# Early loads in quarters, the order of two loads, one scale operation, and evictions split over two tiles

## What was changed

W tiles 0 and 1 and x tile 0 are loaded in quarters of their columns, one quarter behind each turn of h from step G - 18 to G - 7. The load of the first y tile is issued ahead of that of x tile 1, and that of W tile 3 behind the quantising of x tile 0. The row scale `asc` is computed by an operation with one tensor operand and a scalar of each row. From x tile 3 to W tile 7, VectorE and ScalarE evict the second half of one tile and then the first half of the next, in place of both halves of one tile; outputs and squares are put elsewhere in this order. The counts that are waited for on x and W semaphores follow the quarters.

```diff
+            def load_early(k, c):
+                cols = slice(c * D // 4, (c + 1) * D // 4)
+                if k < 2:
+                    sp.dma_start(out=Wn[k][:, cols], in_=W_in[k * 128 : (k + 1) * 128, cols]).then_inc(l_W[k], 16)
+                else:
+                    sp.dma_start(out=xe[0][:, cols], in_=x_own[0:128, cols]).then_inc(l_xe[0], 16)
...
-                if g == G - 14:
+                if g == G - 18:
 
                     sp.wait_ge(a_ln, 2 * NT)
                     ...
-                    for b in range(2):
-                        sp.dma_start(out=Wn[b][:], in_=W_in[b * 128 : (b + 1) * 128, :]).then_inc(l_W[b], 16)
-                    sp.dma_start(out=xe[0], in_=x_own[0:128, :]).then_inc(l_xe[0], 16)
+                if G - 18 <= g < G - 6:
+
+                    load_early(*divmod(g - (G - 18), 4))
...
-            load_x(1)
             sp.wait_ge(l_yst[0], 16 * (NT // 2))
             sp.wait_ge(l_yst[1], 16 * (NT // 2))
             load_y(0)
+            load_x(1)
             load_y(1)
...
-                if b + 2 < NB and b not in (2, 3):
+                if b + 2 < NB and b not in (1, 2, 3):
                     load_W(b + 2)
...
             quant_x(0)
+            load_W(3)
             evac_W(1, 1)
...
             scale_rows(0)
+            evac_q(2, 1)
             for tt in range(3, 8):
                 quant_x(tt)
                 if tt in (4, 5):
                     load_W(tt)
-                evac_q(tt - 1, 1)
+                evac_q(tt - 1, 3)
+                evac_q(tt, 1)
                 if tt < 7:
                     row_scale(tt + 1)
-                evac_q(tt - 1, 3)
                 if tt >= 4:
                     square_r(tt - 4)
             quant_W(4)
-            evac_q(7, 1)
             evac_q(7, 3)
-            square_r(4)
-            for b in range(5, 9):
+            evac_W(4, 1)
+            for b in range(5, 8):
                 quant_W(b)
-                evac_W(b - 1, 1)
                 evac_W(b - 1, 3)
-                if b < 8:
-                    square_r(b)
+                evac_W(b, 1)
+                square_r(b - 1)
+            quant_W(8)
+            evac_W(7, 3)
             scale_rows(1)
+            square_r(7)
...
-                nc.vector.scalar_tensor_tensor(asc[:, tt : tt + 1], damax[:, tt : tt + 1], 1.0 / 127.0,
-                                               drstd[:, tt : tt + 1], OP.mult, OP.mult).then_inc(v_asc, 1)
+                v.tensor_scalar(asc[:, tt : tt + 1], damax[:, tt : tt + 1], drstd[:, tt : tt + 1], 1.0 / 127.0,
+                                OP.mult, OP.mult).then_inc(v_asc, 1)
...
             evac_W(3, 2)
+            evac_q(2, 0)
             for tt in range(3, 8):
                 absmax_d(tt)
-                evac_q(tt - 1, 0)
+                evac_q(tt - 1, 2)
+                act_scale(tt - 1)
                 if tt < 7:
                     add_y(tt + 1)
                 else:
                     absmax_W(5)
-                evac_q(tt - 1, 2)
-                act_scale(tt - 1)
+                evac_q(tt, 0)
                 if tt >= 4:
                     ffn_out(tt - 4)
                 if tt == 6:
                     absmax_W(4)
-            evac_q(7, 0)
             evac_q(7, 2)
             act_scale(7)
+            evac_W(4, 0)
             ffn_out(4)
-            for b in range(4, 7):
+            absmax_W(6)
+            for b in range(5, 8):
+                evac_W(b - 1, 2)
                 evac_W(b, 0)
-                absmax_W(b + 2)
-                evac_W(b, 2)
-                ffn_out(b + 1)
-            evac_W(7, 0)
+                ffn_out(b)
+                if b < 7:
+                    absmax_W(b + 2)
             evac_W(7, 2)
```

More of the change, by code:

```diff
@@ L1111, in add_y @@
             def add_y(tt):
-                v.wait_ge(l_xe[tt % 2], 16 * (tt // 2 + 1))
+                v.wait_ge(l_xe[tt % 2], 16 * (tt // 2 + (1 if tt % 2 else 4)))
                 v.wait_ge(l_ye, 16 * (tt + 1))
@@ L1128, in act_scale @@
                 v.wait_ge(a_rs, 2 * tt + 2)
-                nc.vector.scalar_tensor_tensor(asc[:, tt : tt + 1], damax[:, tt : tt + 1], 1.0 / 127.0,
-                                               drstd[:, tt : tt + 1], OP.mult, OP.mult).then_inc(v_asc, 1)
+                v.tensor_scalar(asc[:, tt : tt + 1], damax[:, tt : tt + 1], drstd[:, tt : tt + 1], 1.0 / 127.0,
+                                OP.mult, OP.mult).then_inc(v_asc, 1)
             def absmax_W(b):
-                v.wait_ge(l_W[b % 2], 16 * (b // 2 + 1))
+                v.wait_ge(l_W[b % 2], 16 * (b // 2 + 4))
                 v.reduce_max(wamax[:, b : b + 1], Wn[b % 2][:], axis=AX.X,
```

## The program it belongs to

```python
def attn(x, A_log, D, x_proj_w, dt_proj_w, dt_proj_b):
    A = -jnp.exp(A_log)
    xp = jnp.einsum('bld,rd->blr', x, x_proj_w)
    dt_in, B, C = ...
    dt = jax.nn.softplus(jnp.einsum('blr,dr->bld', dt_in, dt_proj_w) + dt_proj_b)
    # h = exp(dt A) * h + dt B x ;  y = sum over states of h C
    h0 = ...
    _, ys = jax.lax.scan(step, h0, (dA, dBx, C))
    return jnp.moveaxis(ys, 0, 1) + D * x

def ffn(input_act, weight):                       # weight 4096 x 4096
    w_scale = jnp.max(jnp.abs(weight), axis=-1, keepdims=True) / 127.0
    w_q = jnp.round(weight / w_scale).astype(jnp.int8)
    a_scale = jnp.max(jnp.abs(input_act), axis=-1, keepdims=True) / 127.0
    x_q = jnp.round(input_act / a_scale).astype(jnp.int8)
    acc = jnp.matmul(x_q.astype(jnp.int32), w_q.T.astype(jnp.int32))
    return (acc.astype(jnp.float32) * a_scale * w_scale.T[None, :, :]).astype(jnp.float16)

x = layernorm(x + attn(x, ...))
x = layernorm(x + ffn(x, weight))
```

## Baseline

| | before |
|---|---|
| time, median of 3 runs | 2416.34 us (2416.12 to 2417.45) |
| the profiled execution: its time | 2415.65 us |
| the profiled execution: span of its slowest core (of 8: 2398.7 to 2414.1) | 2414.1 us |
| TensorE (PE) busy | 1584.0 us, 66% |
| VectorE (DVE) busy | 1950.4 us, 81% |
| ScalarE (ACT) busy | 1603.7 us, 66% |
| GpSimd (POOL) busy | 1438.8 us, 60% |
| moved by DMA | 466.58 MB, mean 193 GB/s |

### Its profile

How to read it: one execution, slowest core, us unless ns; L and a number is a source line. 1 busy time by engine, 2 the same in 40 slices (tenths; PEclk the granted TensorE clock), 3 DMA queues, 4 the chain that set the end, 5 groups by cost and what they waited for, 6 DMA issues and landing times.

```text
span 2414.1 us, 48167 instructions; the slowest of 8 cores (2398.7 to 2414.1 us)
## 1 busy us (share of the span) xinstructions
PE 1584.0 (66%) x16304; PEld 1175.4 (49%) x16304; DVE 1950.4 (81%) x1439; ACT 1603.7 (66%) x1603; POOL 1438.8 (60%) x733
## 2 busy tenths in 40 slices
PE   4624666666666666666666666664246699999991
PEld 1214555555556556565555565554123355555540
DVE  1279999999999999999999999997588456555533
ACT  2256888888888888888888888873465444444410
POOL 0016899889889988988988988971122112222220
PEclk9956887777786776778778767786558899999996
DMA  9947999999999999999999999997564556666489
GB/s 313 328 109 138 182 177 174 183 168 181 178 175 179 178 178 165 179 177 177 177 177 179 178 181 176 173 160 172 192 237 157 205 184 226 223 214 210 172 262 334
DMA packets 962951, 466.58 MB, mean 193 GB/s; under 512 B 918036, under 2 KB 926356, under 8 KB 950040
## 3 DMA queue, kind: packets, MB, share of 16 engines
q1 hardware_dynamic: 957240, 383.82, 78.6%
q10 hardware_dynamic: 5472, 79.69, 9.4%
HBM read 205.42 MB, written 39.85 MB: 102 GB/s over the span
## 4 chain that ended last, share of the span: by engine, by line
PE 34%; DVE 26%; issue 16%; DMA 12%; SPq 4%; ACT 4%; POOL 3%; DVEq 1%; ACTq 0%; POOLq 0%
DVE hr L1079 20%; PE ps_F L674 16%; PE ps_I L562 7%; DMA xld<-xT 4%; DMA hT<-hr 3%; PE ps_y L596 3%; PE ps_y L587 2%; PE ps_T L656 2%; DMA ye<-yT_st 2%; SPq L345 2%; DVE slab L1114 1%; POOL wr L1303 1%; SPq L351 1%; DVE dD L1051 1%; PE ps_c L526 1%
## 5 line engine op out<-in xcount | busy, mean ns | idle before, releaser
L1079 DVE TENSOR_TENSOR_SCAN hr<-dAr,carry,ps_I 128x1024 bf16<-128x1024 bf16 x384 | 871.7, 2321 | 21.4 <-PE ps_I L562 21.2
L1303 POOL TENSOR_TENSOR wr<-Er,up 128x1024 bf16<-128x1024 bf16 x367 | 775.9, 2125 | 156.8 <-ACT Er L795 153.4
L804 ACT ACTIVATE dAr<-dto,A_sb 128x1024 bf16<-128x1024 f32 x512 | 585.9, 1145 | 209.4 <-DVE hr L1079 203.3
L562 PE MATMUL ps_I<-diagB,uT 128*128 128x128 bf16 x4096 | 413.9, 261 | 398.4 <-DVE hr L1079 392.7
L562 PEld LDWEIGHTS ps_I<-diagB,uT 128*128 128x128 bf16 x4096 | 332.3, 119 | 471.1 <-issue 467.9
L674 PE MATMUL ps_F<-slab,xqT 128*128 128x512 bf16 x2048 | 465.3, 386 | 0.0
L795 ACT ACTIVATE Er<-dtp,A_sb 128x1024 bf16<-128x1024 f32 x384 | 436.7, 1138 | 15.2 <-DVE wr L1035 9.1
L1314 POOL TENSOR_TENSOR gz<-hr,Crep 128x1024 bf16<-128x1024 bf16 x128 | 272.0, 2125 | 98.7 <-DVE hr L1079 98.7
L596 PE MATMUL ps_y<-hT,diagC 128*128 128x128 bf16 x3072 | 293.8, 256 | 54.5 <-DMA hT<-hr 54.0
L1079 DVE TENSOR_TENSOR_SCAN hr<-dAr,carryZ,ps_I 128x1024 bf16<-128x1024 bf16 x128 | 300.0, 2344 | 23.5 <-PE ps_I L562 17.3
L674 PEld LDWEIGHTS ps_F<-slab,xqT 128*128 128x128 bf16 x2048 | 201.7, 100 | 236.2 <-issue 16.8
(11 more groups left out here) (93 smaller groups left out, 1997.3 us busy)
## 6 DMA issues: line engine op xcount, KB each, us to landing
Wn<-W ACTq DMA_DIRECT2D x30, 2048.0 KB, 9.0
xld<-xT SPq DMA_DIRECT2D x32, 1024.0 KB, 10.7
xp<-xT SPq DMA_DIRECT2D x32, 512.0 KB, 5.3
xo<-xT SPq DMA_DIRECT2D x32, 512.0 KB, 5.0
slab<-x_own SPq DMA_DIRECT2D x8, 2048.0 KB, 10.1
dch<-x_own SPq DMA_DIRECT2D x64, 256.0 KB, 4.8
r_st<-dch SPq DMA_DIRECT2D x56, 256.0 KB, 5.5
yT_st<-yTs SPq DMA_DIRECT2D x32, 256.0 KB, 3.0
```

The source lines that it names most:

```text
L562: mm = pe.matmul(ps[:, c * 128 : (c + 1) * 128], uT[i % 2][:, c * 128 : (c + 1) * 128], diagB[:, o : o + 128], start=True, stop=True)
L804: act.activation(dAr[g % 4][:], dto[i % 3][:], AF.Exp, scale=A_sb[:, g : g + 1]).then_inc(a_dA, 1)
L1079: nc.vector.tensor_tensor_scan(hr[g % 5][:], dAr[g % 4][:], ps_I[place[("O", g)] % 2][:], first, OP.mult, OP.add).then_inc(v_O, 1)
L1303: g_.tensor_tensor(wr[k % 4][:], Er[k % 3][:], up[i % 2][:], OP.mult).then_inc(g_w, 1)
```

## Forecast, written ahead of the run

From about 1630 to 1932 us no engine is full; order and waits bound the kernel. Terms of 11, 12, 4 and 20 us sum to 47 us, giving 2369 us, expected between 2352 and 2389 us.

## Timing with the edit

New time over old: 0.9832, so faster.

The changed kernel took 2374.0, 2376.8 and 2377.6 us where the kernel before took 2416.34 us; a run of 2432.2 us, in which one die ran slower than the other, is left out. The ratio to the kernel before is 0.9832 with a 95% interval of 0.981 to 0.9855, which is 40.6 us less (2416.34 times 0.0168).

What follows compares the result with a forecast made beforehand.

Steps and rivals of the forecast that it cites:

- The way to slower that was feared: Last eighteen scan steps: quarters choke turns of h, scan loses 45 us, time about 2428 us; chance of slower 0.03.
- The scan: Scan's end: twelve quarters over twelve steps, begun four steps sooner, let turns of h through; about 11 us won.
- The first y: First addition of y: its load, ahead of x and with one W tile put off, lands sooner; about 12 us won.
- The scale: 128x1 scale on VectorE: 3.30 us becomes short, though VectorE would mostly wait for GpSimd or y anyway; about 4 us.
- The evictions: W tiles 4 to 7: split evictions break the 13.62 us loop, TensorE leaves 9 to 11 us a turn; about 20 us.

## Looking back

### Why the prediction was right, and where its terms were off

The kernel became 40.6 us faster because three separate waits between the scan and the second slab were shortened, and what was won there reached the end: 17.5 us in the stretch of W tiles 4 to 7, 13.1 us at the first addition of y, and 10.8 us in the scan. The prediction named these three and the scale, and added 20, 12, 11 and 4 us to 47; the time of 2376.8 us lies 8 us above the predicted 2369 and inside the range of 2352 to 2389. Two of the four terms stand on their mechanism, one was too large, and one came out near its size for another reason than the one given. The way to slower that was feared, quarters that choke the turns of h, did not come: the scan lost 2.8 us and not 45.

- **The scan, predicted 11 us, measured 10.8.** The step was that a block of loads holds up the next turn of h and that quarters let it through, leaving 2 or 3 us. The idle time before the scans fell from a mean of 13.6 to 2.8 us. With the quarters alone the kernel took 0.9951 of the time before; with the same quarters and the same early start, but as one block, a scan stood still for 11.9 to 16.0 us again and the kernel was 12.6 us slower than with the turns between them. So the turns between the loads are what spares the scan, and neither the cutting nor the earlier start; whether by their place in the queue or by the slower pace of the loads is open.
- **The first y, predicted 12 us, measured 13.1.** The step was that y was queued behind an x tile and shared the engines with two W tiles. VectorE's wait fell from 18.31 to 3.69 us. Of the two means that the change has, the order of x and y on the queue does it: with W tile 3 loaded early again, the first addition came no later (12.9 to 15.0 us after the scan), while with the quarters alone, where x stayed ahead of y, VectorE waited 14.3 to 18.4 us, although y left ahead of W tile 2 and W tile 3 followed just as late. But the order of y and x does not bring the whole win by itself: with this part run alone, the load of W tile 2 overtook y on four cores of eight, and there only about half of it came (21.5 to 22.8 us after the scan, against 15.7 to 16.1 on the others and a median of 27.2 before). With the early loads begun four steps sooner, as quarters or as one block, y left in time on every core; the prediction did not see that this part leans on the first.
- **The scale, predicted 4 us, measured none that can be told.** The step was that the scale would become short and that VectorE would then mostly wait for GpSimd or for y anyway. The operation did fall from 3.30 to 0.20 us, but the 4 us that were still kept have no wait behind them, and the term was mis-sized: VectorE waited 3.19 us for the same centring, or 5.60 us for a y tile. With the old operation put back in the changed kernel the ratio was 0.9829 against 0.9832. Two scales of eight were short before, and the new order of evictions alone made four more short (0.15 us); the stretch from the first addition of y to the maximum of x tile 7, where nearly all of them lie, then took a median of 139.0 us, against 139.3 before and 138.5 in the changed kernel. What the new operation would win in the old order was not run.
- **The evictions, predicted 20 us, measured 17.5.** That the loop through product, output and square would be broken was right, and with the new order alone the stretch fell from a median of 89.2 to 72.7 us. The step that failed is what was said to remain. The prediction let TensorE's two halves and their transposes set 9 to 11 us a tile; the pace of 10.0 and 10.9 us a tile fits, but that is luck, for the chain shows another limit: quantise (3.6 us), load of the W tile after next into the buffer just freed (7.62 and 8.67 us), its maximum (4.43 us), and 4 to 5 us of evictions, transposes and a square, once for every two tiles, since there are two buffers. The chains of four other cores show the same loop, with W loads of 8.2 to 10.1 us. TensorE is no fuller in this stretch than it was. The windows view tells it (start and end, length, then busy time of PE, PEld, DVE, ACT and POOL, then TensorE's clock, the DMA share and GB/s), of the slowest core before:

```profile
1851.00:1932.00 81.00, 57.25 (x352) 31.51 (x351) 39.36 (x53) 37.97 (x29) 11.06 (x12) 0.84 0.47 165
```

and of the slowest core after:

```profile
1824.00:1886.00 62.00, 44.60 (x311) 25.78 (x310) 40.02 (x49) 36.61 (x29) 9.69 (x11) 0.86 0.59 192
```

TensorE was busy for 57.25 of 81 us before and for 44.60 of 62 after, 71 and 72%; the DMA share rose from 0.47 to 0.59. The next thing to shorten there would be the wait for W, not TensorE.

One more 1.3 us was lost behind the first output of slab 1, inside the spread between cores. The three parts run alone (evictions, quarters, y ahead) won 14, 12 and 9 us, 35 together. The 6 us that are missing to 40.6 fit the first addition of y, which came a median of 18.8 us after the scan with y ahead alone and 14.1 us in the changed kernel; but the intervals of the ratios are about as wide as these 6 us, so this is argued and not shown.

### What to carry to other kernels

A large load issued in a queue that also feeds a running loop is paid by the first transfer behind it: cut it, and put the loop's own transfers between the pieces; cutting and starting sooner, without them, did not spare the loop here. Where a loop in the chain of waits goes through several engines, moving one engine's wait to the next round breaks it; before a gain is put on it, follow the remaining chain through the buffers that are filled again, for the limit behind it may be a load. The order of two loads can hang on when others before them were begun: look at it on every core, not on the slowest alone. Saving an operation's time is worth nothing where the next instruction waits for the engine that had held it up.

### What the runs showed of the hardware

A 128x1 operation of VectorE with two tensor operands in memory took 3.29 us while GpSimd centred a tile, ending with it, and 0.15 us otherwise; the form with one tensor operand and a scalar per row took 0.20 us under the same centring. This is what the Trainium skill states in "SBUF — State Buffer", section "Who interferes with whom": an instruction of VectorE with two inputs in that memory contends with one of GpSimd that reads it, over a shared pair of ports that is an exclusive lock. The trace agrees, with 3.29 against 0.20 us.

A y tile of 1 MB whose load was issued 0.4 us ahead of that of a 2 MB W tile on another queue was added 6.9 us after its issue; on another core of the same run, where it was issued 0.8 us behind, 12.8 us after. The Trainium skill, "DMA: Bandwidth & Descriptors", section "Issuing engines are not separate DMA queues", says that transfers issued by different engines run on the same DMA engines and interleave. These two cores agree that such loads hold each other up; nothing here shows how the engines divided their time.
